# The new x of the first attention formed on Pool instead of VectorE, one block of keys earlier

**Profiler page.** The page is one execution under the profiler, slowest core; times in us unless marked ns, Lnnn a source line. Parts: engine busy times, 40 slices in busy tenths (PEclk is TensorE's granted clock), DMA queues, the critical chain, the costliest instruction groups (busy, mean ns, idle before and its releaser), DMA issues. The chain is left out here.

```text
span 1004.5 us, 20601 instructions
## 1 busy us (share of the span) xinstructions
PE 844.3 (84%) x5765; PEld 369.9 (37%) x5765; DVE 738.1 (73%) x1630; ACT 608.1 (61%) x1161; POOL 320.4 (32%) x623
## 2 busy tenths in 40 slices
PE   2079999888888898898823699999999999999994
PEld 1034554444444454454320133333333333333331
DVE  3175877786958787777165788898989798989852
ACT  1136776566656666666520177777777777777783
POOL 3243545454544554535341101121212121212020
PEclk9578999899999999999865599999999999999998
DMA  4422412325242242402145002011020202030000
GB/s 125 120 71 71 121 34 72 94 60 128 65 109 59 57 118 57 118 13 55 26 109 129 2 2 53 20 39 44 15 69 12 70 11 69 11 70 12 3 12 10
DMA packets 53015, 58.68 MB, mean 58 GB/s; under 512 B 8672, under 2 KB 43312, under 8 KB 52912
## 3 DMA queue, kind: packets, MB, share of 16 engines
q1 hardware_dynamic: 51952, 56.68, 22.3%
q10 hardware_dynamic: 960, 0.79, 0.2%
HBM read 29.35 MB, written 27.30 MB: 56 GB/s over the span
## 5 line engine op out<-in xcount | busy, mean ns | idle before, releaser
L856 DVE TENSOR_REDUCE nm<-work 128x1 f32<-128x512 f32 (+3 forms) x864 | 518.8, 660 | 95.7 <-PE work L615 58.8
L761 ACT ACTIVATE E<-st 128x512 f32<-128x512 f32 (+1 forms) x864 | 448.5, 589 | 160.5 <-PE st L634 148.1
L611 PE MATMUL work<-kk,qpad 98*128 98x512 bf16 (+3 forms) x1024 | 341.0, 355 | 39.5 <-DMA kk<-k_scr 15.4
L634 PE MATMUL st<-qpad,kk 101*128 101x512 bf16 (+3 forms) x1024 | 298.0, 347 | 26.8 <-ACT E L761 14.4
L652 PE MATMUL pv<-E,vpad 128*32 128x512 f32 (+3 forms) x2048 | 235.7, 533 | 10.3 <-POOL E L1016 7.4
L611 PEld LDWEIGHTS work<-kk,qpad 98*128 98x128 bf16 x1024 | 101.2, 99 | 179.0 <-DVE nm L856 88.3
L634 PEld LDWEIGHTS st<-qpad,kk 101*128 101x128 bf16 x1024 | 92.0, 99 | 136.7 <-ACT E L761 68.9
L1016 POOL TENSOR_SCALAR_AFFINE_SELECT E<-E 128x512 f32<-128x512 f32 x128 | 81.7, 639 | 159.4 <-ACT E L761 159.0
L615 PE MATMUL work<-tri_sb,id 128*128 128x128 bf16 x512 | 99.4, 224 | 0.0
L1027 POOL CAST nms<-nm 128x16 bf16<-128x16 f32 x64 | 13.0, 203 | 253.0 <-DVE nm L856 253.0
L775 ACT COPY mT<-work 12x512 bf16<-12x512 bf16 x64 | 36.7, 574 | 71.3 <-PE work L623 71.3
(11 more groups left out here) (115 smaller groups left out, 685.9 us busy)
## 6 DMA issues: line engine op xcount, KB each, us to landing
q_scr<-parts SPq DMA_DIRECT2D x192, 64.0 KB, 2.0
k_scr<-parts SPq DMA_DIRECT2D x192, 64.0 KB, 2.0
qpad<-q_scr SPq DMA_DIRECT2D x64, 192.0 KB, 4.8
kk<-k_scr SPq DMA_DIRECT2D x32, 384.0 KB, 6.5
x_all<-x SPq DMA_DIRECT2D x8, 256.0 KB, 5.5
out<-x_all SPq DMA_DIRECT2D x8, 256.0 KB, 2.3
qpad<-mT ACTq DMA_DIRECT2D x64, 12.0 KB
pen<-m_scr SPq DMA_DIRECT2D x8, 80.0 KB, 4.2
```

The costliest lines, as they stand in the source:

```text
L611: mm = nc.tensor.matmul(o, qpad[0:MAX_ROW, par, c, h, i * 128:(i + 1) * 128], kk[0:MAX_ROW, par, p * S:p * S + keys], start=True, stop=not ...
L634: mm = nc.tensor.matmul(bank[:, a * queries:(a + 1) * queries], kk[0:ROWS, par, p * S + kb * 128:p * S + (kb + 1) * 128], qpad[0:ROWS, par ...
L761: nc.scalar.activation(E[:, kb, heads[0]:heads[-1] + 1, 0:queries], src, ACT.Exp, scale=SCALE).then_inc(g["exp_done"], 1)
L856: nc.vector.tensor_reduce(nm[:, m % 2, i, heads[0]:heads[-1] + 1], src, AX.X, ALU.max, negate=True).then_inc(g["max_done"], 1)
```

**Old kernel.**

- median of 3 runs: 1001.71 us (1000.21 to 1008.14)
- the profiled execution: 1006.19 us, span 1004.5 us
- TensorE matmul busy: 844.3 us (84%)
- VectorE busy: 738.1 us (73%)
- ScalarE busy: 608.1 us (61%)
- Pool busy: 320.4 us (32%)

**Reference program.**

```python
x = x + _layernorm(_L0_attn_ref(_layernorm(x), ...))   # causal, softmax(q k / sqrt(8)) v, then Wo
x = x + _layernorm(_L0_ffn_ref(_layernorm(x), ...))    # two classes of tokens, each sees its own class and 5 registers

def _layernorm(x, axis=-1, eps=1e-05):
    m = jnp.mean(x, axis=axis, keepdims=True)
    v = jnp.var(x, axis=axis, keepdims=True)
    return (x - m) / jnp.sqrt(v + eps)
```

**Patch.** In the first attention Pool runs the operations of the new x, as it does in the second, for all batches but the last, whose steps stand behind the last turn and stay on VectorE. The two halves stand one slot earlier in the list, right behind the slot that holds the second half of the statistics; this list serves both attentions.

```diff
 def posted(first):
     return [("reg", first), ("oT", first + 1), ("y", first + 2), ("y_stats0", first + 2), ("y_stats1", first + 3),
-            ("x_new0", first + 5), ("x_new1", first + 6)]
+            ("x_new0", first + 4), ("x_new1", first + 5)]
...
 # VectorE
-                            elif kind.startswith("x_new") and (causal or part is after):
+                            elif kind.startswith("x_new") and part is after:
...
 # Pool
-                            elif kind.startswith("x_new") and not causal and part is not after:
+                            elif kind.startswith("x_new") and part is not after:
```

**Predicted.** The prediction took TensorE as busiest in the first attention, with VectorE's maxima and Pool's selects on its path. A loss of 7 x 0.7 = about 5 us gave 1007 us; it predicted 1006.5 us, between 998 and 1015 us.

**After the run.** The edit cost 0.75% of the run time.

The changed kernel took 1012.49 us (median of 20 runs, 1006.65 to 1018.04) where the kernel before took 1005.97 us (median of 20 runs, 998.85 to 1013.2). The ratio is 1.0075, with a 95% interval of 1.0053 to 1.0097: slower by 0.75%. The profiled executions have spans of 1012.6 and 1004.5 us.

What follows compares the result with a forecast made beforehand.

Steps and rivals of the forecast that it cites:

- one loss, 0.3 to 1.3 us per batch: First attention, seven batches: the second half on Pool delays select and product, summed as 7 x 0.7 = about 5 us.
- the place that was read: First attention, profile stretch around the select at 203.66 us, before which Pool was idle for 1.75 us.
- The second half: First attention, Pool: 2.9 us of work before the select at 203.66 us, moving it to about 206.5 us.
- some of this is absorbed: First attention: later waits absorb some of the 0.3 to 1.3 us lost per batch, hence 0.7 us each.
- The first half fills the gap: First attention, Pool: the first half's 1.6 us fit the 1.75 us idle before the select at 203.66 us.
- VectorE hardly gains: First attention: next statistics, begun at 206.51 us, need x, which Pool has only at about 206.5 us; VectorE waits instead.
- strongest way to the other side: VectorE, not Pool, sets the pace in most stretches; most of 15 us comes through, about 990 us; over 1% faster: 0.15.
- the 15 us freed on VectorE: First attention: VectorE loses four operations of 0.35 us and one 0.69 us add per batch, for seven batches.
- nothing would change in the second attention: Second attention: the same work only moves one block earlier on an engine with room; nothing counted.

**Why the prediction was right, and which of its steps failed.**

**The time and its direction were right, the sum behind them only by luck.** Forecast were 1006.5 us against 1001.7 us, 0.5% slower, with a range of 998 to 1015 us; measured were 1012.5 against 1006.0 us, 0.75% slower. The prediction added up one loss, 0.3 to 1.3 us per batch behind the second half. It put two larger terms at nothing: a gain from the earlier slots (8.6 us) and the cost of the first half (10.0 us), both read in one trace each from the stretches about the seven places where a new x is formed. These two nearly cancel, which is why the sum came out near.

**The main cause is Pool's time for the moved work, ahead of its selects.** Pool needs 4.4 us per batch for what took VectorE 2.1 us by the medians and 3.4 us at the place that was read, near 200 us. Its queue runs in order, and behind this work stand the selects, which zero half of the diagonal blocks and which TensorE's products with the values await: TensorE waits 12.1 us for them between 130 and 505 us, where it was 5.1. With Pool's operations cut to one column and all else left as in the change, the ratio went from 1.0075 to 0.9899, so Pool's time costs about 1.8%. With the statistics of the new x set one slot later, so that VectorE waits for Pool no more, the change still cost 1.36% against the same shift on the kernel before. So the loss does not need VectorE's wait. The late selects have about the size of the loss: in the middle turns the move costs 2.0 us per place, against the new x on VectorE in the same slots, and TensorE waits 2.1 us there for two late selects; with the second half alone on Pool the cost is 0.7 us and the wait 0.65 us. No run took the delay of the selects alone away: with the second half put behind its select, that wait went and VectorE's grew from about 4 to 6 us, and the kernel took 1.0115 of the time before.

**The second half was timed right at the place that was read.** The prediction let the second half (2.9 us) move a select to 206.5 us, its product to 207.2 us, the statistics of the new x to about 206.5 us, and TensorE's next stretch to 209.2 us, 1.3 us late. With both traces set to one clock they came at 206.5, 207.2, 206.8 and 209.0 us, 1.1 us late. It also said that some of this is absorbed: the next power of the statistics on Pool is 0.4 us late. Part of this match is luck: the second half began where the first half, late itself, let it begin. With the second half alone on Pool TensorE waited 0.65 us for that select, not 1.36.

**"The first half fills the gap" was wrong.** The gap of 1.75 us stands ahead of the second select, but the first half comes ahead of the first one, behind six other operations of Pool, and in the kernel before that select was already late: it began 1.0 us after ScalarE had finished the exponentials. So the first half delayed it by its full 1.6 us. TensorE waited 0.8 us for it in the middle turns, and about 2 us at both places of the last turn (0 and 0.9 us before), where a projection of 1.16 us that TensorE otherwise runs ahead of the product is missing. The halves alone settle which one costs. With the first half alone on Pool the kernel took 1.0113 of the time before (1.0073 to 1.0153); with the second alone 1.001 (0.9974 to 1.0045), with neither but in the earlier slots 0.9948 (0.9912 to 0.9984). At the seven places the first half alone costs 10.0 us more than neither, the second 3.2 us. The prediction had charged the loss to the second half.

**"VectorE hardly gains" was right.** In the change VectorE turns its relief into 27.8 us of waiting over seven batches. TensorE's waits for the maxima did fall, from 9.8 to 3.0 us between 130 and 505 us, but they fell to 2.9 us with the new x left on VectorE in the earlier slots. With the new x nearly free on Pool the kernel gained 1.0%; the earlier slots alone gained 0.5% of it, and the other 0.5%, about 5 us, is not clear of the intervals, and at the seven places it is 1.8 us. The prediction's strongest way to the other side, by which most of the 15 us freed on VectorE comes through (990 us), does not hold.

**The earlier slots in the first attention were put at nothing.** With the new x left on VectorE they gained 0.5% (0.9948), and 8.6 us at the seven places. At the place that was read, the statistics of the new x then start 2.0 us sooner against the select, and TensorE no longer waits 1.0 us for the maxima behind them. Against that yardstick, moving the work to Pool cost 1.3% (1.0075 - 0.9948), or 12.9 us at the seven places. That nothing would change in the second attention was right, to 0.01 us in the first trace and 1.3 us in the second.

**What stays open.** The seven places of the new x add up to about 4.3 us between the first traces, and the interval of the runs is 5.3 to 9.8 us (0.53 to 0.97% of 1006 us). The largest stretch between the traces outside these places is one of 4.35 us, about the start of the last turn, where TensorE waits for the maxima by DMA and its mean granted clock is 0.79 (1.00 in the kernel before). With the slots alone moved, and nothing on Pool, that stretch is longer by 4.36 us, so it is not Pool's time; a second trace of the changed kernel has 2.2 us there. Whether the longer waits for Pool make such dips more frequent was not settled. Nor is the full loss of the first half alone explained. Its trace has the waits named above, but it gains in the middle turns, and 5 us of its loss is one stop at a turn of the second attention, where VectorE stood 3.46 and 3.17 us before two reads of maxima for nothing that the profile shows. The trace with the second half alone has such a stop too (3.66 and 2.39 us, and a second attention of 410.9 us instead of 405.9), so it does not belong to the first half.

**What to carry to other kernels.**

An engine that is 32% busy can still be the wrong place for work, when its queue is in order and the next thing in it is what the bottleneck waits for: look for the operation that the new one will stand in front of, in its real place in the list, and not at the idle time near by. Check that place also in the first and last turn of a loop, where the work that hides a delay may be missing. Where a move both relieves one engine and loads another, shrink the moved operations to one column: it prices the load apart from all else, here a loss of 1.8% over a gain of 1.0%. And where a change also reorders steps, run the new order by itself: here it had half of that gain, without the move.

**What was not expected of the hardware.**

VectorE's operations of the new x were dearer before than their median said: 347 ns at the median, but up to 1214 ns, and 493 ns at the median in the seven batches that moved. The slow ones stand beside Pool's work, in the kernel before:

```profile
203.66 0.63 POOL L1016 TENSOR_SCALAR_AFFINE_SELECT E<-E 128x512 f32<-128x512 f32 x1 [1.75 <-ACT E L761]
203.69 1.81 DVE L932 TENSOR_SCALAR y_sb<-y_sb,mv,rstd 128x128 f32<-128x128 f32 x2
...
204.26 1.16 POOL L1076 TENSOR_TENSOR parts<-res,parts 128x512 bf16<-128x512 f32 x1
```

The two operations of VectorE took 1.81 us together where two medians are 0.69 us, and each of them (0.68 and 1.21 us) ends 0.08 us behind one of Pool's two. The Trainium skill, "SBUF — State Buffer", section "Terms", says that VectorE and GpSimd share a pair of SBUF ports, which one of them holds for a whole instruction while the other is blocked; these rows agree. The trace with only the slots moved agrees too: there the same operations meet less of Pool's work, the longest takes 726 ns, and the 28 of the seven batches take 11.0 us where they took 16.6. So VectorE's work was dearer than the 2.1 us per batch that the medians gave, and the earlier slots alone take part of that away. Pool took 792 ns for an operation of 128x128 that VectorE does in 347 ns at the median (2.3 times), and 1273 against 693 ns for the add (1.8 times). The Trainium skill, "GPSIMD Engine Reference", section "Performance versus the Vector engine", gives a ratio of 1.96 for an add of two tensors of 2048 columns; the 1.8 here, at 512 columns, is near it, and the operation with one tensor is no better.
